# First attention on all 128 rows: zeroed tails in the score operands, 32 stationary columns in the value matmuls

**Trace summary.** The page is one execution under the profiler, slowest core; times in us unless marked ns, Lnnn a source line. Parts: engine busy times, 40 slices in busy tenths (PEclk is TensorE's granted clock), DMA queues, the critical chain, the costliest instruction groups (busy, mean ns, idle before and its releaser), DMA issues.

```text
span 576.6 us, 8430 instructions
## 1 busy us (share of the span) xinstructions
PE 429.2 (74%) x2949; PEld 342.7 (59%) x2949; DVE 336.2 (58%) x1119; ACT 211.2 (37%) x468; POOL 78.4 (14%) x106
## 2 busy tenths in 40 slices
PE   4659989687877996776798886877736736597790
PEld 3335655354876996655588665664623525397790
DVE  2755655569572554346686866888769686445011
ACT  2312445322532231224553553326412522265560
POOL 6000000005141014051000000000010011203022
PEclk9855899855898998869999897988876956598896
DMA  5797992002506524390300000000000000521722
GB/s 115 225 316 204 294 264 81 2 0 80 144 23 203 167 79 127 108 316 16 107 1 1 2 0 1 0 2 0 0 1 1 1 1 5 144 44 33 209 56 68
DMA packets 63099, 49.61 MB, mean 86 GB/s; under 512 B 5169, under 2 KB 58578, under 8 KB 63058
## 3 DMA queue, kind: packets, MB, share of 16 engines
q1 hardware_dynamic: 59890, 45.34, 27.6%
q0 software_dynamic: 1536, 3.15, 1.8%
q10 hardware_dynamic: 1632, 0.59, 0.4%
HBM read 36.61 MB, written 12.45 MB: 85 GB/s over the span
## 4 chain that ended last, share of the span: by engine, by line
PE 40%; DVE 28%; issue 10%; DMA 8%; POOL 7%; ACT 6%; SPq 0%; POOLq 0%; DVEq 0%
PE ps L686 34%; POOL rstd L625 3%; DVE XN L1450 2%; DVE st L1466 2%; DVE late L1445 2%; DMA big<-xs_rows 2%; DVE X L1719 1%; ACT big L1211 1%; PE ps L711 1%; DVE sc L1491 1%; DVE qm L1445 1%; DMA qm<-q_rows 1%; POOL qm L655 1%; DVE qm L1450 1%; POOL xs_rows L644 1%
## 5 line engine op out<-in xcount | busy, mean ns | idle before, releaser
L625 POOL TENSOR_TENSOR rstd<-veps,neg_half 128x4 f32<-128x4 f32 x22 | 22.4, 1016 | 353.8 <-DVE veps L1449 301.2
L686 PE MATMUL ps<-qm,late 128*128 128x128 f32 (+2 forms) x224 | 45.0, 297 | 6.1 <-DVE sc L1568 4.1
L1568 DVE TENSOR_REDUCE sc<-ps 128x2 f32<-128x512 f32 (+1 forms) x48 | 32.3, 690 | 28.5 <-PE ps L686 28.4
L1258 ACT ACTIVATE big<-ps 128x512 f32<-128x512 f32 x48 | 28.4, 597 | 48.1 <-PE ps L686 47.9
L686 PE MATMUL ps<-qm,w_big 128*128 128x128 f32 x344 | 45.7, 283 | 0.0
L686 PEld LDWEIGHTS ps<-qm,w_big 128*128 128x128 f32 x344 | 43.1, 200 | 0.5 <-issue 0.5
L686 PEld LDWEIGHTS ps<-w2t,big 128*128 128x128 f32 x312 | 39.6, 202 | 5.3 <-ACT big L1308 2.7
L686 PE MATMUL ps<-w2t,big 128*128 128x128 f32 x312 | 40.9, 286 | 2.0 <-ACT big L1308 1.2
L1445 DVE TENSOR_TENSOR big<-ps,big 128x384 f32<-128x384 f32 x32 | 17.6, 556 | 38.9 <-PE ps L686 36.7
L1183 ACT ACTIVATE big<-ps 128x512 f32<-128x512 f32 (+3 forms) x46 | 21.7, 497 | 40.3 <-PE ps L686 24.1
L686 PEld LDWEIGHTS ps<-qm,late 72*128 72x128 bf16 (+1 forms) x224 | 28.3, 163 | 11.7 <-DVE sc L1568 4.4
(11 more groups left out here) (319 smaller groups left out, 923.3 us busy)
## 6 DMA issues: line engine op xcount, KB each, us to landing
w_big<-in_L_ffn_W SPq DMA_DIRECT2D x16, 256.0 KB, 6.5
big<-xs_rows SPq DMA_DIRECT2D x12, 256.0 KB, 3.3
ys_rows<-big SPq DMA_DIRECT2D x12, 256.0 KB, 2.5
k_rows<-big SPq DMA_DIRECT2D x6, 384.0 KB, 4.9
q_rows<-big SPq DMA_DIRECT2D x6, 384.0 KB, 5.6
late<-k_rows SPq DMA_DIRECT2D x8, 288.0 KB
qm<-q_rows SPq DMA_DIRECT2D x8, 288.0 KB
w12n<-in_L_ffn_W SPq DMA_DIRECT2D x9, 256.0 KB, 3.5
```

What stands on the lines that cost most here:

```text
L625: nc.gpsimd.tensor_tensor(rstd[:, k, :], veps[:, k, :], neg_half[:, :], ALU.pow).then_inc(S("rstd"), 1)
L686: return nc.tensor.matmul(o, l, r, start=start, stop=stop, **at)
L1258: nc.scalar.activation(exps(u, n), bank(u, k % 3), ACT.Exp, scale=ATT).then_inc(S(f"ex{u}"), 1)
L1568: last = nc.vector.tensor_reduce(to, bank(u, k % 3).rearrange("p (h k) -> p h k", h=4 if g < 0 else 2), AX, ALU.max)
```

**Timings so far.**

| what | value |
|---|---|
| median of three runs | 572.9 us (572.62 to 578.39) |
| the profiled execution's own time | 578.4 us |
| its span in the profile | 576.6 us |
| mean granted TensorE clock of it | 0.837 of full speed |
| TensorE matmul / weight load busy | 429.2 us (74%) / 342.7 us (59%) |
| VectorE / ScalarE / GpSimd busy | 336.2 (58%) / 211.2 (37%) / 78.4 us (14%) |

**Reference program.**

```python
q = jax.nn.relu(query @ Wq + bq)
k = jax.nn.relu(key @ Wk + bk)
v = jax.nn.relu(value @ Wv + bv)
...
scores = jnp.einsum('bqhd,bkhd->bhqk', qh, kh) / jnp.sqrt(jnp.float32(D))
causal = jnp.tril(jnp.ones((S, S), jnp.bool_))
scores = jnp.where(causal[None, None], scores, jnp.float32(NEG))
probs = jax.nn.softmax(scores, axis=-1)
out = jnp.einsum('bhqk,bkhd->bqhd', probs, vh).reshape(B, S, H * D)
out = out + q
return _layer_norm(out, gamma, beta)
```

**Patch.** The score matmuls and the `pick` matmul take all 128 partitions of their operands in place of the first 72. The 56 others hold zeros: GpSimd sets `qm` and `late` to zero for both halves near the start, and the queue that loads the chunks waits for that. The value matmuls take 32 stationary columns in place of 9; columns 9 to 31 are those of the following heads or ones, and their results are not used. For that the value buffer has 32 more columns and is filled with ones as a whole.

```diff
-        FCw = sb("FC", [P, NT * HEADS * (HD + 1)])
+        FCw = sb("FC", [P, NT * HEADS * (HD + 1) + WIDE])
...
+                sp.wait_ge(S("blank"), 2 * u + 2)
                 sp.wait_ge(S(f"stored{u}"), 96)
                 load_chunk(u, 0)
                 load_chunk(u, 1)
...
-            nc.gpsimd.memset(values0[:, :, :, HD:HD + 1], 1.0).then_inc(S("const"), 1)
+            nc.gpsimd.memset(FCw[:, :], 1.0).then_inc(S("const"), 1)
...
+            def l0_attention(L, u):
+                rsqrt()
+                yield
+                if u == 0:
+                    for v in range(2):
+                        nc.gpsimd.memset(qm[:, v, :, :], 0.0).then_inc(S("blank"), 1)
+                        nc.gpsimd.memset(late[:, v, :, :], 0.0).then_inc(S("blank"), 1)
+                yield
...
-                    mm(o[:, j, :], q_chunk(u, c)[0:SPLIT, h, q0:q0 + P], k_chunk(u, c)[0:SPLIT, h, 256 * b:256 * b + n], j == 0, False)
+                    mm(o[:, j, :], q_chunk(u, c)[:, h, q0:q0 + P], k_chunk(u, c)[:, h, 256 * b:256 * b + n], j == 0, False)
...
-                    mm(o[:, j, :], k_chunk(u, c)[0:SPLIT, h, k0:k0 + P], q_chunk(u, c)[0:SPLIT, h, q0:q0 + n], j == 0, False)
-                    mm(o[:, j, :], pick[0:SPLIT, h, :], tops(u)[0:SPLIT, q0:q0 + n], False, False)
+                    mm(o[:, j, :], k_chunk(u, c)[:, h, k0:k0 + P], q_chunk(u, c)[:, h, q0:q0 + n], j == 0, False)
+                    mm(o[:, j, :], pick[:, h, :], tops(u)[:, q0:q0 + n], False, False)
...
-                    ins = mm(bank(u, 3)[32 * h:32 * h + HD + 1, q0:q0 + n], values0[:, tok(t, u), HC4 * c + h, :], src,
+                    at = (HD + 1) * (HEADS * tok(t, u) + HC4 * c + h)
+                    ins = mm(bank(u, 3)[32 * h:32 * h + WIDE, q0:q0 + n], FCw[:, at:at + WIDE], src,
                              not last, last, tile_position=(0, 32 * h))
...
+                dve.wait_ge(S("const"), 12)
                 need(dve, "v0_ps", u)
```

More of the change, by code:

```diff
@@ L57 @@
 SPLIT = 9 * HD
+WIDE = 32
 def slots0():
@@ L198, in build @@
         FB = sb("FB", [P, NT * P])
-        FCw = sb("FC", [P, NT * HEADS * (HD + 1)])
+        FCw = sb("FC", [P, NT * HEADS * (HD + 1) + WIDE])
         FC = FCw[:, 0:NT * P].rearrange("p (t d) -> p t d", t=NT)
-        values0 = FCw[:, :].rearrange("p (t h e) -> p t h e", t=NT, h=HEADS)
+        values0 = FCw[:, 0:NT * HEADS * (HD + 1)].rearrange("p (t h e) -> p t h e", t=NT, h=HEADS)
         FD = sb("FD", [P, NT * P])
@@ L677, in l3_ffn @@
                 yield
-            weave({0: rsqrts_at(N0, 0, N0 - 1), 1: l0_ffn, 2: rsqrts_at(8, 0), 3: rsqrts_at(4 + 2 * E1, 0), 4: rsqrts_at(9, 0),
+            def l0_attention(L, u):
[6 more added lines that the diff above has]
+                yield
+                for _ in range(N0 - 3):
+                    yield
+                rsqrt()
+                yield
+            weave({0: l0_attention, 1: l0_ffn, 2: rsqrts_at(8, 0), 3: rsqrts_at(4 + 2 * E1, 0), 4: rsqrts_at(9, 0),
                    5: rsqrts_at(8, 0), 6: rsqrts_at(14, 0, 9, 13), 7: l3_ffn})
```

**Estimate beforehand.** The first attention was taken as bound by TensorE, much of it at half clock. Clock -13 us, against 3 us of chunk-load waits, 2 us of VectorE tails and 0 to 1 us of zeroing: about -8 us, giving 565.0 us, range 556 to 574.

**Effect.** Run time went up by 0.56%.

| | before | after |
|---|---|---|
| median of 42 runs each | 577.18 us (571.65 to 595.57) | 578.93 us (574.97 to 583.53) |
| ratio after to before | | 1.0056, 95% interval 1.0037 to 1.0076 |
| mean granted clock, median over the runs | 0.843 (29 runs beside the experiments) | 0.855 |
| the profiled execution: time, span, clock | 578.4, 576.6, 0.837 | 577.97, 576.2, 0.860 |

Every ratio here leaves disturbed runs out, so it can differ from the ratio of the two medians. The change is slower by 0.56%, about 3.2 us of 577. The forecast was 565 us with a range of 556 to 574 us. It started from 572.9 us, the median of three runs; over 42 runs the kernel before took 577.18 us, so 4.3 us of the distance are none of the change's. The two profiled spans, 576.6 and 576.2 us, do not show this, but the single stages do.

The account below looks back on a forecast made before the run.

Parts of the forecast that it names:

- the zeroing stays off the path: Near the start: four GpSimd fills take about 16 us at most, end at 26 us before the chunk loads, cost 0 to 1 us.
- the wide matmuls raise the clock: First attention and second half's tail: filling the array raises TensorE's clock from 0.50 soon after the attention starts.
- Longer weight loads: TensorE's weight loads: 72 rows take 116 ns and 128 rows 115 ns, so the extra rows cost and save nothing in themselves.
- 13 us for the clock: Both half-clock stretches at full clock: 19 us become about 9.5 and 7.0 us about 3.5, together -13.
- 19 us and 7 us at half clock: TensorE-bound stretches at clock 0.50: first attention, 40 to 59 us, and the second half's tail, 118 to 125 us.
- waits for chunk loads: In those two stretches, with DMA share already 0.91 and 0.78: a loss put at 3 us against the clock's gain.
- tails set by VectorE: With TensorE at full clock, tails that VectorE then sets: a loss put at 2 us.
- The sentence on the other side: Zero rows do not count for the clock; fills hold up the second half's normalisation and chunk loads: 576 us; slower 0.08.

**Why the prediction was wrong.**

**The main cause: GpSimd's fills hold VectorE.** The four fills of 8 KB per partition run from 10.90 to 17.93 us, and VectorE's normalisation of the first half, issued at 10.97 us beside them, takes 7.62 us in place of 1.11 us. The transposes, the projection of q, its split into parts and its store all follow from it, so that the stores of q go out 5.5 us later (25.33 against 19.78 us). The first score matmuls start at 35.5 to 35.8 us in the three traces that have the fills on GpSimd, and at 30.4 to 31.2 us in the four traces of other variants that have not. The profiled run of the kernel before started them at 32.67 us after a chunk load of 7.01 us. With the fills alone, and the matmuls as before, the kernel took 583.08 us, a ratio of 1.0106 (1.0063 to 1.0149) or 6.1 us of 577. With the full change and the same fills given to VectorE ahead of its first input, it took 575.92 us, ratio 0.9988 (0.9953 to 1.0022): the slowdown is gone. That move of the fills brought the statistics after the first half's attention from 109.91 to 105.23 us. It did the same, from 104.41 to 99.81 us, where in both kernels the next layer's weights were loaded later.

**The step that failed first: "the zeroing stays off the path".** The prediction priced the fills by their length, at most 16 us, and by the chunk loads that wait for their end, at 26 us, and so put them at 0 to 1 us. Both bounds were safe: four fills took 7.0 us and ended at 17.93 us. It did not ask who runs beside them. Its 0 to 1 us measured 6.1 us by the median times (3.6 to 8.6 us by the interval), and 4.6 to 4.7 us in the two pairs of traces above. That two engines are separate in the program does not make them free of each other.

The Trainium skill has this rule (SBUF — State Buffer, Who interferes with whom): VectorE and GpSimd share a pair of ports, which whoever comes first holds for the whole instruction while the other is blocked, and a `tensor_scalar` on VectorE can be of the kind that needs it. The trace agrees: the two `TENSOR_SCALAR` at the head took up to 7,048 ns beside the fills, with a third at 328 ns once they were over. The page speaks of single instructions; here VectorE did not get in between four fills that followed each other, and waited for all of them. No run isolates the ports: the move to VectorE changed the engine and the place of the fills together.

A smaller delay that the prediction did not name comes from the longer fill with ones: that fill takes GpSimd 1.09 us in place of 0.33 us, and XN starts 0.80 us later (10.97 against 10.17 us). With it but without the zero fills the stores of q went out at 19.98 us, and without either at 19.78 and 20.01 us, so it cost nothing there.

**What held: the wide matmuls raise the clock.** The median of the mean granted clock is 0.832 with the fills and narrow matmuls, 0.855 with the full change, and 0.861 with the full change and the fills on VectorE, against 0.843 to 0.845 for the kernel before. With the 32 columns alone it is 0.845. From 26 to 150 us, the stretch of the change, the granted clock is 0.71, 0.75, 0.78 and 0.78 in the four traces with 72 rows and 0.85, 0.85, 0.86 and 0.88 in the four with 128 rows. So rows of zeros count, if not by themselves then together with the 32 columns; rows alone were not run. Longer weight loads were rightly put at nothing: 104 ns at 128 rows beside 105 ns for the mask's.

**The mis-sized term: 13 us for the clock; it was worth about 3.** The prediction halved 19 us and 7 us at half clock. Dividing the two ratios that share the fills, 1.0056 / 1.0106 = 0.995, gives 2.9 us; an estimate from both intervals is 0 to 5.6 us. In the two traces the second half's statistics come at 143.43 us with the fills alone and at 143.68 us with the full change, so in these two executions the wide matmuls had gained nothing up to there. The same stretch in both, the fills alone first (columns as in all windows: PE, PEld, DVE, ACT, POOL busy; clock, DMA share, GB/s):

```profile
26.00:150.00 124.00, 103.01 (x877) 63.81 (x876) 81.63 (x270) 43.66 (x76) 12.50 (x15) 0.75 0.58 170
26.00:150.00 124.00, 93.74 (x875) 60.74 (x875) 81.26 (x269) 43.54 (x76) 12.51 (x15) 0.86 0.60 170
```

TensorE was busy 9.3 us less, and idle 9.3 us more. Three things are behind the small gain.

- The 19 us at half clock were one execution's. The same 72-row matmuls ran at 1.00, up to 105 us, from about 44 us when the next layer's weights were loaded later, from 56 us with the fills alone, from 57 us with the 32 columns alone, and from 61 us only in the profiled run of before. What the change can give back is the mean over runs, and the profiled run was near the late end of what these traces show.
- Time at half clock is not all TensorE's to set: from a mean clock of 0.832 to one of 0.855 the time at half clock falls by 2 x 0.023 x 577 = 27 us, which would be 13 us if TensorE were the limit in all of it, an estimate from the two medians; 2.9 us were measured.
- Part of the gain turned into waits for chunk loads. In the trace after, TensorE stands still for 1.22 and 3.76 us before 54.13 and 62.44 us, both ended by the load of `qm`; the profiled run of before has no such wait there. The prediction allowed 3 us for this and the trace shows 5.0. A fall of the clock followed the second wait: TensorE stood still to 62.44 us, and from 64 to 67 us the granted clock was back at 0.50. With the fills on VectorE there are two such waits up to 62 us (4.1 us) and one of 0.48 us before 76.01 us, and with the weights loaded later there are none after 50 us. The 2 us that the prediction gave to tails set by VectorE were not measured apart. But the time does not prove more than that: the later weights gained 0.6% with the change (1.0056 to 0.9997) and 0.7% without it (0.9927).

**The sum as measured:** fills +6.1 us, wide matmuls -2.9 us, together +3.2 us, against -8 us forecast. The second figure comes from dividing the ratios, so that the two add up proves nothing. The sentence on the other side, which gave 576 us, had the right mechanism in part, "the fills hold up the second half's normalisation", but named the wrong half, and went with no gain of the clock. The second half's normalisation took 1.11 us at 27.83 us, untouched by the fills.

**What stays open.** Whether the wide matmuls gain more once nothing else is in the way: with the fills on VectorE and later weights the ratio is 0.9883 (0.9831 to 0.9936), against 0.9927 (0.9881 to 0.9973) for later weights alone. The intervals overlap, and at the end of the stage the two traces are 0.64 us apart (135.24 and 135.88 us). Where the 2.9 us of the ratios arise is open too: between the traces of the fills alone and of the full change they open after 143 us, in layers whose text is the same. Nor was a place for the fills on GpSimd tried that avoids the normalisation.

**What to carry to other kernels.**

A fill that looks free on GpSimd has to be laid beside what VectorE does in that very stretch: its price is VectorE's delay, and here 7.0 us of fills cost 6.1 us (3.6 to 8.6) of a 577 us kernel. A stretch at half clock in one trace is not yet a gain to be had: compare the mean clock over many executions, and ask which share of that stretch TensorE sets, before the whole stretch is halved in the sum. When an engine is made faster in a stretch where the DMA share is 0.9, look for the next load it needs: part of the gain may be found there as a wait, as it was here.

**What the runs showed of the hardware that was not expected.**

- TensorE can be busy without a gap and stay at half clock. From 42 to 58 us before the change its matmuls filled 16.00 of 16.00 us at 0.50, with ends of matmuls that the profile models. The Trainium skill (TensorE: Matmul & The Clock Gate, What's actually happening) says that the default state is throttled and that activity releases it, by how busy the engine is; here 16 us without a gap did not release it. The median of the mean clock rose with the wide matmuls, 0.832 to 0.855 between two kernels with the same fills, although the added rows held zeros; with the 32 columns alone it was 0.845, as before.
- When the clock rises differs much between kernels that are nearly the same: the same matmuls of 72 rows ran at 1.00, up to 105 us, from about 44, 56, 57 and 61 us in the traces of four kernels that differ in their fills, their load order or their value matmuls.
- It goes the other way round too. With VectorE filling the buffers and then copying, three `affine_select` of 128x512 on GpSimd took 3.7 us in place of 1.9 us:

```profile
L618 POOL TENSOR_SCALAR_AFFINE_SELECT w<-w 128x512 bf16<-128x512 bf16 x3 | 3.7, 1240 | 0.3
```

That row is of the groups by form of the full change with the fills on VectorE, 0 to 13 us. Which of VectorE's instructions held GpSimd there was not isolated.
